# The depthwise convolution of three of four sequences: diagonal products on TensorE in place of taps on VectorE

## The diff under test

For sequences 1 to 3 the three multiply-adds on VectorE are gone. ScalarE copies the projection's PSUM tile to `hid` without scale or bias. TensorE then makes four products of it with 128 x 128 diagonal matrices, one for each tap, the moving tile shifted by the lag, summed into the same PSUM bank (task `p_cv`). ScalarE reads the sum twice, with the bias: once for `u` and once for its tanh. The eight tiles' diagonals (four taps each, 128 x 512) are formed by GpSimd at the start, written to a new DRAM table `wc`, next to a copy of the projection's weights; a load of a ring slot for sequences 1 to 3 then brings one tile's weights and its diagonals, where before it brought the weights of two tiles. The DMA queue holds all later loads, from `w_x` of sequence 0 on, until the table is written. A PSUM bank is now given back after the tanh, and the plan is changed to match. Sequence 0 keeps the old form.

```diff
--- before.py
+++ after.py
@@ -101,6 +101,15 @@
             put(rank, task, engine, us, *after)
             after = ((task, engine),)
         return after[0]
+
+    def free(b, n):
+
+        m = n - banks(b)
+        if n >= UC + banks(b):
+            return ((("p_gz", b, m), "dve"),)
+        if n >= UC and b == 0:
+            return ((("p_bs", 0, 0), "dve"),)
+        return ((("p_th", b, m), "act"),) if b else ((("p_ev", b, m), "dve"),)
 
     for q in range(UNITS):
         b, first = q // 3, NST * q
@@ -153,13 +162,18 @@
                   (("p_th", b - 1, UC - 1), "dve") if b else None, (("p_bs", b - 1, 0), "dve") if b else None)
         at = chain(20, ("p_nrm", b, 0), [("act", 2.7), ("dve", 2.9)], (("p_sq", b, KC - 1), "pe"))
         for n in range(UC):
-            put(20, ("p_mm", b, n), "pe", 3.6, at, (("p_ev", b, n - banks(b)), "dve") if n >= banks(b) else None,
+            put(20, ("p_mm", b, n), "pe", 3.6, at, *free(b, n) if n >= banks(b) else (None,),
                 (("p_mm", b, n - 1), "pe") if n else None, (("folded", 0, 0), "dve") if b == 1 else None,
                 (("p_gz", b - 1, 2 * UC - 4 + n), "dve") if b > 1 and n < 4 else None)
-            chain(20, ("p_ev", b, n), [("act", 0.75), ("dve", 2.6)], (("p_mm", b, n), "pe"),
+            chain(20, ("p_ev", b, n), [("act", 0.65)] if b else [("act", 0.75), ("dve", 2.6)], (("p_mm", b, n), "pe"),
                   (("p_ev", b, n - 1), "act") if n else None,
                   (("p_bb", b - 1, 1), "pe") if b > 1 else None, (("u_out", b - 1, n // 4), "act", 9) if b > 1 else None)
-            chain(20, ("p_th", b, n), [("act", 0.6), ("dve", 0.7)], (("p_ev", b, n), "dve"))
+            if b:
+                put(20, ("p_cv", b, n), "pe", 2.2, (("p_ev", b, n), "act"), (("p_cv", b, n - 1), "pe") if n else None)
+                chain(20, ("p_th", b, n), [("act", 1.25), ("dve", 0.7)], (("p_cv", b, n), "pe"),
+                      (("p_th", b, n - 1), "act") if n else None)
+            else:
+                chain(20, ("p_th", b, n), [("act", 0.6), ("dve", 0.7)], (("p_ev", b, n), "dve"))
             if b and n % 4 == 3:
                 put(20, ("u_out", b, n // 4), "act", 0.1, (("p_th", b, n), "dve"))
         put(20, ("p_bc", b, 0), "pe", 3.6, (("p_th", b, UC - 1), "dve"))
@@ -171,8 +185,7 @@
         if b:
             put(20, ("t_out", b, 0), "act", 0.1, at)
         for n in range(UC, 2 * UC):
-            free = ("p_gz", b, n - banks(b)) if n >= UC + banks(b) else ("p_ev", b, n - banks(b)) if b else ("p_bs", b, 0)
-            put(35, ("p_mm", b, n), "pe", 3.6, (free, "dve"), (("p_mm", b, n - 1), "pe"))
+            put(35, ("p_mm", b, n), "pe", 3.6, *free(b, n), (("p_mm", b, n - 1), "pe"))
             chain(35, ("p_gz", b, n), [("act", 0.6), ("dve", 0.7)], (("p_mm", b, n), "pe"),
                   (("z_out", b - 1, (n - UC) // 4), "act", 9) if b > 1 else None,
                   (("p_gz", b, n - 1), "act") if n > UC else None)
@@ -320,6 +333,8 @@
 
 
     t, b, n = task
+    if t == "p_mm" and b and n < UC:
+        return "p_cv", b, n
     if t in ("p_mm", "mix") and n % 2 == 0:
         return t, b, n + 1
     if t in ("p_bc", "p_bb") and n == 0:
...
@@ -446,6 +461,7 @@
         egu = nc.dram_tensor("egu", [EXP, KC, P, 2 * FE], f32).ap()
         xrows = nc.dram_tensor("xrows", [NBLK * P, HID], f32).ap()
         yrows = nc.dram_tensor("yrows", [NBLK * P, HID], f32).ap()
+        wc = nc.dram_tensor("wc", [UC, P, SLOT], f32).ap()
         su = nc.dram_tensor("su", [SEQS, 2, P, 4 * TOK], f32).ap()
         sz = nc.dram_tensor("sz", [SEQS, 2, P, 4 * TOK], f32).ap()
         st = nc.dram_tensor("st", [SEQS, P, TOK], f32).ap()
@@ -567,6 +583,9 @@
                     copies.append((egu[e, :, :, g * FE + f:g * FE + f + w].rearrange("k p m -> p k m"),
                                    w_egu[cc].rearrange("p (g k m) -> p g k m", k=KC, m=P)[:, g, :, m:m + w]))
 
+        def diag(n):
+            return (hid[:, 4 + n, :] if n < UC - 1 else T1[:, 0, :]).rearrange("p (k j) -> p k j", j=P)
+
         def xb(j):
             return hid[:, 6 + j % 2, :]
 
@@ -587,11 +606,15 @@
             fold, left, n = 0, 0, []
             downs = {}
             for t, b, i in order["pe"]:
-                if t == "p_mm" and i % 2 == 0:
+                if t == "p_mm" and b and i < UC:
+                    n.append((wc[i],) + of("h_conv", b, i + 1))
+                elif t == "p_mm" and i % 2 == 0:
                     n.append((w_in[i // 2],) + of("h_mm", b, i + 2))
                 if t == "p_mm" and b and i % 2 == 0:
                     n += [("relay", k, 0) for k in range(left, min(left + 3, len(copies)))]
                     left = min(left + 3, len(copies))
+                if t == "p_bc" and i == 0 and b == 0:
+                    n.append(("diag", 0, 0))
                 if t == "p_bc" and i == 0:
                     n.append((w_x,) + of("h_tr", b, 1))
                 elif t == "p_bb" and i == 0:
@@ -655,6 +678,16 @@
                             sp.dma_start(eb[:, :], ebias).then_inc(s["eb_in"], 16)
                         sp.dma_start(*copies[item[1]]).then_inc(s["relay"], 16)
                         continue
+                    if item[0] == "diag":
+                        for h in range(2):
+                            sp.dma_start(wc.rearrange("(a h) p m -> h a p m", h=2)[h, :, :, 0:KC * P],
+                                         w_in[0:UC // 2, :, h * KC * P:(h + 1) * KC * P]).then_inc(s["wc"], 16)
+                        sp.wait_ge(s["diag"], UC)
+                        sp.dma_start(wc[0:UC - 1, :, KC * P:].rearrange("c p m -> p c m"), hid[:, 4:4 + UC - 1, :])\
+                            .then_inc(s["wc"], 16)
+                        sp.dma_start(wc[UC - 1, :, KC * P:], T1[:, 0, :]).then_inc(s["wc"], 16)
+                        sp.wait_ge(s["wc"], 64)
+                        continue
                     if item[0] == "rows":
                         _, b, j = item
                         if j < 2:
@@ -739,14 +772,16 @@
                         pe.matmul(ps[:, 6, :], ones, ht[:, n % 2, :], start=(n == 0), stop=(n == KC - 1))\
                             .then_inc(s["h_stat"], 1)
                     elif t == "p_mm":
-                        if n % 2 == 0:
+                        if b and n < UC:
+                            cur["w"] = cur["u", n] = slot()
+                        elif n % 2 == 0:
                             cur["w"] = slot()
                         if b == 0 and n == 1:
                             pe.wait_ge(*of("h_rstd", b, 1))
                         if b == 1 and n == 0:
                             pe.wait_ge(s["set"], 2)
                         if banks(b) <= n < UC:
-                            pe.wait_ge(*of("h_conv", b, n - banks(b) + 1))
+                            pe.wait_ge(*of("h_th" if b else "h_conv", b, n - banks(b) + 1))
                         elif b == 0 and n == UC:
                             pe.wait_ge(*of("h_bcf", b, 1))
                         elif b == 0 and n == UC + 1:
@@ -754,16 +789,23 @@
                         elif n >= banks(b) + UC:
                             pe.wait_ge(*of("h_gz", b, n - banks(b) + 1 - UC))
                         elif n >= UC:
-                            pe.wait_ge(*of("h_conv", b, n - banks(b) + 1))
+                            pe.wait_ge(*of("h_th", b, n - banks(b) + 1))
                         elif b > 1:
                             pe.wait_ge(*of("h_gz", b - 1, UC - 4 + n + 1))
                         for k in range(KC):
                             if n == 0:
                                 pe.wait_ge(*of("h_xn", b, k + 1))
-                            o = (n % 2) * KC * P + k * P
+                            o = (n % 2 if n >= UC or b == 0 else 0) * KC * P + k * P
                             i = pe.matmul(ps[:, bank(b, n), :], cur["w"][:, o:o + P], hx[:, k, :],
                                           start=(k == 0), stop=(k == KC - 1))
                         i.then_inc(s["h_mm"], 1)
+                    elif t == "p_cv":
+                        pe.wait_ge(*of("h_up", b, n + 1))
+                        for lag in range(TAPS):
+                            o = (KC + TAPS - 1 - lag) * P
+                            i = pe.matmul(ps[:, bank(b, n), lag:], cur["u", n][:, o:o + P], ucb(b)[:, n, 0:TOK - lag],
+                                          start=(lag == 0), stop=(lag == TAPS - 1))
+                        i.then_inc(s["h_conv"], 1)
                     elif t == "p_bc":
                         if n == 0:
                             cur["x"] = slot()
@@ -1131,8 +1173,13 @@
                             act.wait_ge(*of("h_tr", b - 1, 2))
                         if b > 1 and n % 4 == 0:
                             act.wait_ge(s[f"u_out{n // 4}"], 16 * (b - 1))
-                        act.activation(ucb(b)[:, n, :], ps[:, bank(b, n), :], ACT.Identity, bias=c("conv_bA", n),
```

(22 more changed lines are left out.)

## The program it belongs to

```python
def causal_conv1d(x, w, b):
    y = jax.lax.conv_general_dilated(x.transpose(0, 2, 1), w, window_strides=(1,), padding=[(K - 1, 0)], dimension_numbers=('NCH', 'OIH', 'NCH'), feature_group_count=DI)
    return (y + b[None, :, None]).transpose(0, 2, 1)
...
x = rmsnorm(hidden_states, input_ln_w)
proj = x @ w_in.T
u, gate = jnp.split(proj, 2, axis=-1)
u = jax.nn.silu(causal_conv1d(u, conv_w, conv_b))
ssm_p = u @ w_x.T
...
y = selective_scan(u, A, Bm, Cm, D_skip, dt)
y = y * jax.nn.silu(gate)
```

## Baseline

| | |
|---|---|
| median of 3 runs | 3151.66 us (3150.8 to 3157.52) |
| the profiled execution | 3149.89 us, span 3147.8 us |
| VectorE (DVE) busy | 2461.9 us, 78% of the span |
| TensorE matmul (PE) busy | 2395.0 us, 76% |
| ScalarE (ACT) busy | 1234.9 us, 39% |
| GpSimd (POOL) busy | 1054.0 us, 33% |
| chain that ended last | PE 38%, DVE 32%, issue 14%, ACT 8%, POOL 3%, DMA 3% |

### Its profile

One profiled execution on the slowest core, in us unless ns is written; L12 is line 12 of the kernel. 1 busy time (PEld: TensorE's weight loads), 2 busy tenths in 40 slices (PEclk: granted clock), 3 DMA queues, 4 the chain that ended last, 5 costly groups with the idle time before them and its releaser, 6 DMA issues.

```text
span 3147.8 us, 20459 instructions
## 1 busy us (share of the span) xinstructions
PE 2395.0 (76%) x6316; PEld 1147.8 (36%) x6316; DVE 2461.9 (78%) x1928; ACT 1234.9 (39%) x1970; POOL 1054.0 (33%) x291
## 2 busy tenths in 40 slices
PE   5687899228969876689688875896887838969965
PEld 1243333103424443334344433343443324445532
DVE  5997997998979998899799889897998993121132
ACT  4434454424353452552434534524345332021222
POOL 0342233354434445424344454244444530000000
PEclk7887999558979998699889987898899869979986
DMA  2125552202212764022116740221265502216920
GB/s 78 34 100 167 177 180 69 102 0 85 64 37 86 221 225 138 25 95 66 41 64 222 236 148 25 87 67 40 76 199 186 173 0 81 77 44 225 297 65 14
DMA packets 156573, 339.60 MB, mean 108 GB/s; under 512 B 30448, under 2 KB 47856, under 8 KB 151792
## 3 DMA queue, kind: packets, MB, share of 16 engines
q1 hardware_dynamic: 130864, 261.41, 26.4%
q10 hardware_dynamic: 20480, 60.10, 5.2%
q0 software_dynamic: 5120, 16.78, 1.6%
HBM read 296.16 MB, written 57.54 MB: 112 GB/s over the span
## 4 chain that ended last, share of the span: by engine, by line
PE 38%; DVE 32%; issue 14%; ACT 8%; POOL 3%; DMA 3%; ACTq 0%; SPq 0%; DVEq 0%; POOLq 0%
DVE hb L1523 12%; PE ps L719 6%; PE ps L902 6%; PE ps L764 5%; PE ps L909 5%; DVE hb L1531 4%; DVE hb L1436 4%; POOL ya L1802 2%; DMA ring<-in_w_edn 2%; PE ps L1036 2%; PE ps L945 2%; PE ps L832 2%; PE ps L875 1%; DVE sm L1379 1%; ACT T L1318 1%
## 5 line engine op out<-in xcount | busy, mean ns | idle before, releaser
L1802 POOL TENSOR_TENSOR ya<-ya,hb 128x2048 f32<-128x2048 f32 x188 | 857.6, 4562 | 1383.0 <-DVE hb L1523 1326.5
L1523 DVE TENSOR_TENSOR_SCAN hb<-da,hb 128x2048 f32<-128x2048 f32 x192 | 858.5, 4471 | 2.3 <-ACT da L1076 0.7
L1076 ACT ACTIVATE da<-dl,pk 128x511 f32<-128x511 f32 x768 | 489.3, 710 | 453.8 <-DVE hb L1523 445.7
L1436 DVE TENSOR_TENSOR hb<-du,ps 128x2048 f32<-128x2048 f32 x192 | 436.1, 2271 | 35.0 <-POOL ya L1802 26.1
L1531 DVE TENSOR_TENSOR hb<-hb,ps 128x2048 f32<-128x2048 f32 x192 | 437.6, 2279 | 3.6 <-PE ps L849 2.9
L764 PE MATMUL ps<-V,ring 128*128 128x512 f32 x512 | 237.7, 620 | 30.7 <-DVE V L1464 18.1
L729 PE MATMUL ps<-bct,sel 64*128 64x512 f32 x192 | 106.3, 554 | 191.5 <-DVE hb L1436 181.9
L719 PE MATMUL ps<-ring,hid 128*128 128x512 f32 x544 | 246.8, 610 | 3.8 <-DVE hid L1568 3.1
L926 PE MATMUL ps<-ring,hid 128*128 128x352 f32 x480 | 194.9, 489 | 14.4 <-ACT hid L1289 7.9
L930 PE MATMUL ps<-ring,hid 128*128 128x352 f32 x480 | 190.2, 479 | 13.0 <-ACT X L1306 12.9
L902 PE MATMUL ps<-T,ring 128*128 128x512 f32 x352 | 167.6, 621 | 28.7 <-DVE T L1556 19.4
(11 more groups left out here) (265 smaller groups left out, 3324.8 us busy)
## 6 DMA issues: line engine op xcount, KB each, us to landing
ring<-egu SPq DMA_DIRECT2D x240, 352.0 KB, 3.9
ring<-in_w_edn SPq DMA_DIRECT2D x72, 512.0 KB, 5.5
ring<-in_w_fgu SPq DMA_DIRECT2D x44, 512.0 KB, 3.7
ring<-in_w_in SPq DMA_DIRECT2D x32, 512.0 KB, 4.0
hid<-xrows SPq DMA_DIRECT2D x60, 256.0 KB, 4.4
yrows<-X ACTq DMA_DIRECT2D x60, 256.0 KB, 4.6
ring<-in_w_egu SPq DMA_DIRECT2D x24, 512.0 KB, 3.3
ring<-in_w_edn SPq DMA_DIRECT2D x60, 192.0 KB, 4.4
```

The lines of the kernel that those rows point to most:

```text
L1076: i = act.activation(dav(n % 2)[:, k, 1:], dl[:, k, 1:], ACT.Exp, scale=Aneg[:, (4 * (u % 3 - 1) if u % 3 else UC) + k, m:m + 1])
L1436: dve.tensor_tensor(hbv(m % NHB), du[:, :, :], wide(ps[:, 5, :], 4), ALU.mult).then_inc(s["dbu"], 1)
L1523: dve.tensor_tensor_scan(hb[:, h, :], da[:, b % 2, :], hb[:, h, :], 0.0, ALU.mult, ALU.add)\
L1802: pool.tensor_tensor(sums, ya[:, :, :], hbv(m % NHB), ALU.add).then_inc(s["acc"], 1)
```

## Forecast, written ahead of the run

The prediction took VectorE's sum of work as the bound, with room on TensorE behind the projections. It summed 57 - 8 - 7 = 42 us and predicted 3110 us, range 3085 to 3142, faster with 0.84.

## On the chip

Run time stayed within half a per cent, down by 0.41%.

| | before | after |
|---|---|---|
| median of 8 runs each | 3152.28 us | 3139.8 us (3132.77 to 3147.74) |
| ratio | | 0.9959, 95% interval 0.9948 to 0.997 |
| the profiled execution | 3149.89 us, span 3147.8 us | 3147.43 us, span 3145.6 us |
| DVE / PE / POOL busy | 2461.9 / 2395.0 / 1054.0 us | 2437.4 / 2488.8 / 1061.8 us |

The change made the kernel 0.4% faster, by 12.5 us in the medians, where 42 us were forecast. The profiled execution of after lies among the longer ones of its eight, so its span is only 2.2 us shorter; what follows compares stretches inside the traces.

What follows compares the result with a forecast made beforehand.

Steps and rivals of the forecast that it cites:

- 96 products at 611 ns, 59 us: TensorE, projections of sequences 1 to 3: the added products take 59 us, stretching the projections by perhaps 30 to 50 us.
- the sum: Whole kernel: 57 us off VectorE's path, less 8 for the loading queue and 7 for waiting scan steps, is 42 us.
- 7 us, for scan steps that wait behind a fuller TensorE or a later ScalarE: Scan beside the projections: steps at times wait for TensorE or ScalarE, giving back 7 us of the gain.
- VectorE fills its freed time with scan steps: VectorE beside the projections of sequences 1 to 3: scan steps that would have come later use the freed time.
- 57 less 7: 57 us: VectorE's 72 multiply-adds, 53.2 us, and 3.7 us idle before them; 7 us: scan steps waiting for TensorE or ScalarE.
- the wait that the prediction named as its danger: Projections bound by TensorE hold up the scan's broadcasting products, VectorE idles; with the table's full wait about 3170 us, slower 0.09.
- The charge for the start: Loading queue held by the table ahead of w_x at 42 us: estimated 17 us, of which 8 us are charged.
- The 72 multiply-adds: VectorE, sequences 1 to 3: their removal takes away 53.2 us and 3.7 us of idle time, 57 us on the path.
- the bigger ring loads: Loads of weights with diagonals for sequences 1 to 3: claimed to be hidden, with no time charged.
- the scan's end moves with VectorE's progress in this stretch: Projections of sequences 1 to 3: VectorE's sum of work sets when the scans of sequence 0 end.

Runs made afterwards that it cites:

- the run with both differences and 3.6 us in the plan: Against the changed kernel: tanh of sequences 1 to 3 in PSUM, diagonals formed later, plan cost of a tile's four products 3.6 us, not 2.2; 3125.18 us, ratio 0.9905.

## Afterwards

### Why the prediction was wrong

**Main cause.** The gain came out at 12.5 us instead of 42 us because the four products of a tile on TensorE are not hidden. The fixed order of VectorE reaches the SiLU's product of a tile, u = (tanh + 1) * u, before TensorE and ScalarE have finished that tile, and the scan steps listed behind it wait too. With 72 of the 96 products left out (three of four taps missing from the result) and nothing else altered, the changed kernel took 3103.68 us instead of 3139.8 us: 36 us. Some 12 us of this were shorter stalls beside GpSimd, told below. On a variant without those stalls (tanh kept in PSUM, diagonals formed later) leaving out the same products gave 39.5 us, while VectorE's work beside the projections stayed the same, 345 and 344 us, and its idle time there fell from 67.5 to 35.9 us. The measured 3139.8 us lies just inside the stated range of 3085 to 3142 us, but that is luck: less than a third of the gain came.

**The work added to TensorE was sized too small.** The prediction took 96 products at 611 ns, 59 us, and took them as hidden behind the scan: the sum had only 7 us, for scan steps that wait behind a fuller TensorE or a later ScalarE. In the trace a float32 product of 128 x 512 is two records: 192 records, 86.5 us busy. Two sets of four, sixteen records back to back, last 7.1 us in this group of TensorE's timeline (start us, us), in a run that kept all four products and differed in where the tanh went and when the diagonals were formed:

```profile
449.04 7.11 PE L806 MATMUL ps<-hid,ring 128*128 128x512 f32 x16
```

The row of the kernel before had already shown it: 376 records of the projection between 290 and 560 us, eight for a tile of four products. The kernel's own plan counts 2.2 us for the four products and 3.6 us for the four of the projection, although both are eight records.

**"VectorE fills its freed time with scan steps" is the step that failed.** Engines follow a list made in advance, so VectorE can fill a wait only with what stands there in the list. From the 17th to the 49th scan step (32 steps and all projections of sequences 1 to 3), VectorE lost 26.5 us of work but idled 4.2 us more, and the stretch shrank by 22.3 us, where the sum had 50 (57 less 7). It was not the wait that the prediction named as its danger: for the scan's broadcasting products VectorE waited 0.2 us in all. It waited 18.2 us for the tanh.

How much of this is the order was tested by raising the cost of the four products in the plan from 2.2 to 3.6 us. On the variant without the stalls, with every product made, VectorE's idle time from the 17th to the 69th step fell from 90.3 to 66.1 us, so the order does set much of that wait; part of the gain is work that moved behind the 69th step. But the plan placed everything behind anew as well. There VectorE was busy 29.2 us longer, partly with the moved work and partly because other products now ran into GpSimd's additions, and the kernel took 3125.18 us, no better than the 3121.08 of the variant. On the changed kernel itself the same new cost won 25.6 us up to the 69th step, 19.7 of them as shorter records of VectorE and only 5.9 as idle time; 20.8 us were lost again behind it, and the kernel took 3137.34 us. What the best order would bring stays open. Delaying the SiLU's product by 6 us in the plan of the variant did not help, at 3132.37 us: much of the wait moved to the scan's broadcasting products.

**A cost that the sum did not have: VectorE stands still while GpSimd reads.** The 24 SiLU products went from 686 to 1981 ns, 30.8 us in all. Before, three multiply-adds that read PSUM stood ahead of each, and no SiLU product took more than 0.693 us; now many of them fall into a GpSimd addition of some 4.5 us and end 0.55 us after it, while those that meet none still take 0.67 to 0.69 us. That the order decides it shows when the plan's cost of the four products is raised to 3.6 us: there the same products took 922 ns each. With the tanh written to PSUM, so that the product reads SBUF once, it took 686 ns again and the kernel 3125.36 us. That is some 14 us by the medians, but only 9.6 lie between the 17th and the 49th step, where the products are, because the wait for the tanh rose from 18.2 to 32.2 us: the two causes hide each other, and their gains do not add up. The Trainium skill, "SBUF — State Buffer", section "Who interferes with whom", says that a VectorE instruction with two SBUF inputs contends with a GpSimd instruction that reads SBUF, and that whichever starts first holds the shared ports to its end. The trace agrees: a product that began at 489.58 us ended at 493.61 us, 0.56 us after the addition.

**The charge for the start was nearly right in size by luck, and wrong in cause.** The prediction charged 8 us for the loading queue, held until the table of diagonals is written; the first scan step came 9.7 us late. The hold is not why: that step began at 71.42 us, ahead of the first held load at 72.51 us. With the diagonals formed later, that load still went out 22 us later than before the change, and the scan began at 61.4 us, 0.4 us earlier than before the change; that kernel took 3131.99 us. What delayed the start was GpSimd forming the diagonals at 16.6 us, just as VectorE made its 16 small set-up copies: they took 4.68 us instead of 1.26, and four small records ahead of them about 1 us each. The convolution behind them began 6.5 us late. Most of the other 3 us is one group of eight TensorE products, 7.10 us at a granted clock of 0.51, close to the lower level of 1.2 GHz, where it had been 4.38 us at 0.82; a run with the same start took 4.47 us for it, so this part is not the change. On the page and section named above the Trainium skill lists `copy` among the operations that can enter a two-port mode and so contend with GpSimd; the copies of this trace, 0.16 us each before and up to 1.02 us after, behaved so.

**What held.** The 72 multiply-adds were 53.2 us of VectorE and are gone, the bigger ring loads cost nothing visible, the scan's end moves with VectorE's progress in this stretch as long as the order behind it stays the same (from the 49th step to the last 1854.4 us before, 1855.7 us after), and the direction was right.

### What to carry to other kernels

Moving work from a full engine to one that looks idle pays only as far as the receiving engine finishes in time for the next step of the full one, and as far as a fixed order lets the full engine run ahead: size the moved work by counting records in a row that does the same operation, and put that measured cost into the plan, but look at what the new plan does to everything behind. Before taking instructions away, look at what they separated: here, with the multiply-adds in place, none of VectorE's 24 two-input products was stretched by GpSimd's additions. When two waits end at the same point, removing one hands most of its time to the other, so test them alone and together.

### What the runs showed of the hardware that was not expected

- A float32 product of 128 x 128 by 128 x 512 is two TensorE records, about 0.43 us apart when run back to back with the granted clock at its upper level, 2.4 GHz (1.00 in the profile); the 592 ns of one record overlap the next.
- VectorE's two-input SBUF product stretched from 0.69 us to as much as 4.39 us beside a GpSimd addition; the same product with one operand in PSUM took at most 0.692 us, in all 24 of the run that kept the tanh in PSUM. In the other direction, in the run with both differences and 3.6 us in the plan, a GpSimd addition that began at 1293.39 us, while a two-input product of VectorE was running, took 5.91 us instead of 4.52.
- TensorE's granted clock from the 17th to the 49th step was 0.79 of full speed on average before, with TensorE busy for 297 of 445 us, and 0.92 after, with 377 of 422 us.
